# A four-stage expert kernel: gate matmuls that wait for the gelu alone, operands of the second choice in PSUM, the first up split on GpSimd, x issued first

**Trace summary.** The page is one execution under the profiler, slowest core; times in us unless marked ns, Lnnn a source line. Parts: engine busy times, 40 slices in busy tenths (PEclk is TensorE's granted clock), DMA queues, the critical chain, the costliest instruction groups (busy, mean ns, idle before and its releaser), DMA issues.

```text
span 342.7 us, 10142 instructions
## 1 busy us (share of the span) xinstructions
PE 333.8 (97%) x2490; PEld 303.0 (88%) x2490; DVE 273.9 (80%) x795; ACT 243.6 (71%) x563; POOL 199.7 (58%) x566
## 2 busy tenths in 40 slices
PE   7899999999999999999999999999999999999996
PEld 5588778889999999999999999999999999996774
DVE  5857959956779888888898888888869999985554
ACT  5556646576677777777777777775688888857773
POOL 6466547687237777777777777774365553007620
PEclk9999999999999999999999999999999999999999
DMA  7999000040000000000000000001730000000113
GB/s 248 410 425 430 24 0 3 0 99 0 2 3 0 2 0 0 0 0 0 0 0 0 0 0 0 0 0 44 162 77 0 1 2 0 0 0 4 63 64 122
DMA packets 7219, 18.71 MB, mean 55 GB/s; under 512 B 3850, under 2 KB 4234, under 8 KB 6666
## 3 DMA queue, kind: packets, MB, share of 16 engines
q1 hardware_dynamic: 6908, 18.05, 15.3%
q10 hardware_dynamic: 288, 0.39, 0.4%
HBM read 15.52 MB, written 2.92 MB: 54 GB/s over the span
## 4 chain that ended last, share of the span: by engine, by line
PE 91%; DVE 2%; issue 1%; ACT 0%; DVEq 0%; ACTq 0%
PE ps L1335 16%; PE ps L1282 10%; PE ps L1325 9%; PE ps L1326 9%; PE ps L1327 9%; PE ps L1289 5%; PE ps L1213 4%; PE ps L1215 4%; PE ps L1214 4%; PE ps L1305 3%; PE ps L1434 2%; PE ps L1244 2%; PE ps L1377 2%; PE ps L1239 2%; PE ps L1238 2%; PE ps L1316 2%
## 5 line engine op out<-in xcount | busy, mean ns | idle before, releaser
L1335 PE MATMUL ps<-hid_buf,slot_down 128*128 128x256 f32 x256 | 75.8, 379 | 0.0
L981 DVE TENSOR_TENSOR hid_buf<-ps,act_buf 128x256 f32<-128x256 f32 x142 | 56.3, 413 | 24.0 <-ACT act_buf L595 23.2
L595 ACT ACTIVATE act_buf<-ps 128x256 f32<-128x256 f32 x142 | 50.7, 378 | 15.6 <-PE ps L1327 7.8
L1325 PE MATMUL ps<-x_hi,shared_hi 128*128 128x256 f32 x128 | 48.0, 375 | 0.0
L1325 PE MATMUL ps<-x_hi,slot_hi 128*128 128x256 f32 x128 | 47.5, 371 | 0.4 <-DVE slot_lo L975 0.4
L1003 DVE SCALAR_TENSOR_TENSOR x<-ps,w_skill,x 128x32 f32 x256 | 45.4, 235 | 0.4 <-PE ps L1335 0.4
L435 POOL COPY slot_x<-arena 128x32 f32 x196 | 45.3, 279 | 0.0
L445 POOL TENSOR_TENSOR x_lo<-slot_x,x_hi 128x256 fp32r<-128x256 f32 x32 | 23.9, 747 | 36.6 <-ACT x_hi L576 36.6
L1282 PE MATMUL ps<-late,slots 128*128 (+1 forms) x304 | 41.7, 281 | 0.3 <-DVE late L1077 0.3
L492 POOL COPY late<-x (+1 forms) x148 | 25.4, 217 | 24.9 <-issue 15.8
L1335 PEld LDWEIGHTS ps<-hid_buf,slot_down 128*128 128x128 f32 x256 | 39.7, 189 | 0.2
(11 more groups left out here) (224 smaller groups left out, 887.2 us busy)
## 6 DMA issues: line engine op xcount, KB each, us to landing
skill_gu<-in_skill_gate_up_dram SPq DMA_DIRECT2D x1, 4096.0 KB, 17.0
l_w<-in_l_dram SPq DMA_DIRECT2D x1, 3092.0 KB, 28.6
skill_gu<-masked_weight SPq DMA_DIRECT2D x6, 384.0 KB
arena<-in_x_dram SPq DMA_DIRECT2D x8, 256.0 KB, 5.3
arena<-in_skill_down_dram SPq DMA_DIRECT2D x1, 2048.0 KB, 22.0
out_dram<-l_w SPq DMA_DIRECT2D x7, 256.0 KB, 2.0
masked_weight<-arena SPq DMA_DIRECT2D x1, 768.0 KB, 5.1
arena<-in_l_dram SPq DMA_DIRECT2D x1, 576.0 KB, 7.7
```

The source lines that it names most:

```text
L595: nc.scalar.activation(act_buf[:, q, :], ps[:, G_BANK + q, 0:UNIT], ACT.Gelu_apprx_tanh).then_inc(act_done, 1)
L981: V.tensor_tensor(hid_buf[:, q, :], ps[:, G_BANK + q, UNIT:2 * UNIT], act_buf[:, q, :], ALU.mult).then_inc(hid_ready, 1)
L1325: T.matmul(y, slot_hi[j][:, w], slot_x_hi[j], start=True, stop=False)
L1335: T.matmul(ps[:, Y_BANK + 1 - j, 0:KC], slot_dn[j][:, bass.ts(c, D)], hid_buf[:, c, :], start=c == 0, stop=c == C0 - 1).then_inc(dn_done, 1)
```

**Timings so far.**

| what | before |
|---|---|
| median of 3 runs | 345.64 us (345.53 to 345.72) |
| the profiled execution's own time | 344.38 us |
| its span | 342.7 us |
| granted clock of TensorE | 1.00 |
| busy share | PE 97%, DVE 80%, ACT 71%, POOL 58% |
| PE busy in 0 to 10 us | 7.44 us |
| PE busy in 10 to 43 us | 31.57 of 33.00 us |
| PE busy in 43 to 77 us | 33.91 of 34.00 us |
| landing of cond (4 KB), from its issue | 2.4 us |
| landing of the shared gate weights (256 KB), from their issue | 2.9 us |

**Computes.**

```python
# layer 0: two of 8 experts for each block (top-2 softmax weights), and a shared one
out = sum_e dense_w[:, e] * (gelu(x @ gate[e]) * (x @ up[e])) @ down[e]   # inner width 512
out = out + (gelu(x @ sh_gate) * (x @ sh_up)) @ sh_down
# layer 1: the expert with the highest score
hidden = silu(x @ W_up[e].T + b_up[e]) * (x @ W_gate[e].T + b_gate[e])    # inner width 256
out = hidden @ W_down[e].T + b_down[e]
# layer 2: a masked weight for each block, mixed by cond
out = einsum('bnt,bot->bno', x, einsum('bg,got->bot', cond, weight * mask)) + bias
# layer 3: a base product and a low-rank one, weighted by cond
out = x @ W_base.T + b_base + lora * SCALING
```

**Change tried.** Six edits. The load of x is the first on SP's queue, and cond goes on ScalarE's queue behind the shared gate weights. Two small tiles of the choice of experts (`cand` and `rest`, 128 x 8) move from SBUF into a PSUM bank. In a unit of the shared expert the gate matmuls wait for the gelu of unit s - 2, and only the up matmuls wait for the product; the gelu of a unit now waits itself for the product of unit s - 2, whose input it overwrites. The lo part of the first full tile's up weights is made by GpSimd, behind its last half-tile gather, and VectorE makes it no more; the semaphore of the two peeled tiles becomes two.

```diff
--- before.py
+++ after.py
@@ -202,7 +202,7 @@
         expert_m = temp(E)
         max1, max2, diff, expd, den = (temp(1) for _ in range(5))
         idx, chosen = temp(2), temp(2)
-        cand, flip, rest, prod = (temp(E) for _ in range(4))
+        flip, prod = temp(E), temp(E)
         iota_ps = ps[:, M_BANK, 0:NE * BT]
         banked = [2 * P + B]
 
@@ -212,6 +212,7 @@
             assert banked[0] <= BANK
             return v if dt == F32 else v.bitcast(dt)
 
+        cand, rest = in_bank(E), in_bank(E)
         onehot, smaller = temp(2 * E), temp(2 * E)
         w12 = temp(2)
         count_sb = temp(4 * E)
@@ -275,7 +276,8 @@
         hi_filled = sem("hi_filled")
         gate_filled = sem("gate_filled")
         up_filled = sem("up_filled")
-        up_filled_dve = sem("up_filled_dve")
+        first_up_filled = sem("first_up_filled")
+        second_up_filled = sem("second_up_filled")
         tile_x_rounded = sem("tile_x_rounded")
         tile_x_split = sem("tile_x_split")
         dn_filled = sem("dn_filled")
@@ -351,7 +353,6 @@
                 cols = slice(t * BANK, (t + 1) * BANK)
                 sp.dma_start(xT[:, cols], x_dram[:, cols]).then_inc(x_loaded[t], 16)
 
-            sp.dma_start(logits[:], cond).then_inc(cond_loaded, 16)
             load_x(0)
             sp.dma_start(raw_shared[:, I:GU], sh_up).then_inc(up_loaded, 16)
             sp.dma_start(raw_shared_dn, sh_dn).then_inc(down_loaded, 16)
@@ -477,6 +478,10 @@
             gather_x(0, tile_cols(pool, 0)).then_inc(x_filled, 1)
             for h in range(GR, NH):
                 gather_half(h)
+            expert, = tile_experts(pool, 0, 1)
+            pool.wait_ge(hi_filled, 1)
+            nc.gpsimd.tensor_tensor(slot_lo[0][:, up], skill_gu[:, bass.ds(expert, 1), up], slot_hi[0][:, up].bitcast(F32),
+                                    ALU.subtract).then_inc(first_up_filled, 1)
             split_tile_x(0, 0)
             gather_x(1, tile_cols(pool, 1)).then_inc(x_filled, 1)
             next_tile(1, 1, first=True)
@@ -520,6 +525,7 @@
         @block.scalar
         def _(act):
             act.dma_start(raw_shared[:, 0:I], sh_gate).then_inc(gate_loaded, 16)
+            act.dma_start(logits[:], cond).then_inc(cond_loaded, 16)
 
             def round_x(t, j):
 
@@ -536,6 +542,8 @@
 
             def gelu_shared(s, j):
                 act.wait_ge(gu_done, 2 * s + 1)
+                if s >= 2:
+                    act.wait_ge(hid_ready, 2 * s - 2)
                 nc.scalar.activation(wide_act[:, j, :], ps[:, G_BANK + 2 * j, :],
                                      ACT.Gelu_apprx_tanh).then_inc(act_done, 2)
 
@@ -1017,7 +1025,7 @@
                         dve.wait_ge(hi_filled, t + 2)
                         split_half(1 - j, gate, expert).then_inc(gate_filled, 1)
                     if c == 1 and first:
-                        split_half(1 - j, slice(I, GU), expert).then_inc(up_filled_dve, 1)
+                        split_half(1 - j, slice(I, GU), expert).then_inc(second_up_filled, 1)
                         out_half(NH - 1)
                     if c == 1 and not first:
                         cols = tile_cols(dve, t - 1)
@@ -1049,8 +1057,6 @@
                     if u == 10:
                         dve.wait_ge(hi_filled, 1)
                         split_half(0, gate, expert).then_inc(gate_filled, 1)
-                    if u == 12:
-                        split_half(0, slice(I, GU), expert).then_inc(up_filled_dve, 1)
 
 
             dve.wait_ge(skills_loaded, 32)
@@ -1247,12 +1253,13 @@
             def unit_shared(s):
 
                 t, c = divmod(s, C0)
-                pe.wait_ge(hid_ready, 2 * s - 2)
+                pe.wait_ge(act_done, 2 * s - 2)
                 if c == 0:
                     pe.wait_ge(x_split, t + 1)
                 gate_or_up(ps[:, G_BANK + 2 * (c % 2), :], c * P, t % 2)
                 if s >= 3:
                     down_shared_lo(s - 3)
+                pe.wait_ge(hid_ready, 2 * s - 2)
                 gate_or_up(ps[:, G_BANK + 2 * (c % 2) + 1, :], I + c * P, t % 2)
                 if s == 2:
                     pe.wait_ge(down_split, 1)
@@ -1339,7 +1346,7 @@
                 pe.wait_ge(tile_x_split, t + 1)
                 pe.wait_ge(gate_filled, t + 1)
                 if peeled:
-                    pe.wait_ge(up_filled_dve, t + 1)
+                    pe.wait_ge(second_up_filled if t else first_up_filled, 1)
                 else:
                     pe.wait_ge(up_filled, t - 1)
                 for c in range(C0):
```

**After the run.** Run time stayed within half a per cent, up by 0.42%.

The change made the kernel slower: 346.25 us (median of 20 runs) against 344.44 us (median of 20 runs of the kernel before, on the same chips); ratio 1.0042, 95% interval 1.0032 to 1.0051. I had forecast 343.1 us, and 342.3 to 344.4. The kernel before has two levels: 13 of its 20 runs took 344.3 to 344.7 us, seven took 345.5 to 345.9. The three runs ahead of the prediction, whose median of 345.64 us the forecast was counted from, were all of the upper level; the profiled one (344.38) is of the lower.

What follows compares the result with a forecast made beforehand. TensorE, busy 97% of the span, was taken to set the time, so only its stops pay: +0.6 (start) - 2.6 (shared stage) - 0.5 (first full tile) = -2.5 us, giving 343.1 us, between 342.3 and 344.4.

Steps and rivals of the forecast that it cites:

- Step 1, the start: Start of the kernel: cond on ScalarE's queue behind the gate weights delays the first real matmul by 0.4 to 0.9, say 0.6 us.
- Step 2, the shared stage: Shared expert: TensorE's stops shrink by nearly 1.6 us (third product), 0.35 (at 9.86) and 0.85 (four smaller); 2.6 taken of 2.8.
- Step 3, the first full tile: Before 96.29 us: GpSimd has the up split ready early, so 0.5 us of TensorE's 0.57 us stop goes.
- The way to the other side: Cond over 1.5 us later and new VectorE holds cutting the shared-stage gain under 1 us: 346.4 us; chance of slower 0.03.

**Why the prediction was wrong.**

**The main cause.** The change as a whole took the kernel from 344.44 to 346.25 us, and the cause is one of its edits, the order of the loads. cond, 4 KB of router scores, was moved from the head of SP's queue to ScalarE's queue, behind 256 KB of gate weights, while x went out first on SP's. It arrived 2.5 us later (5.85 instead of 3.33 us), and since the choice of the first expert, the exponential and the rounding of x stand in one line behind it, TensorE's first real matmul came at 8.59 instead of 6.05 us. TensorE idled for 3.16 us in that wait and was then granted half its clock for about 3 us, which cost another 1.3. With the old order of the loads alone put back, the changed kernel took 342.40 instead of 346.25 us; with the new order alone put into the kernel before, that took 348.1 instead of 344.4 us (its lower level).

**Where the time went**, by the start of the same matmul in the traces, in us against the kernel before:

| matmul | before | changed kernel | changed, cond first again |
|---|---|---|---|
| first real one | 6.05 | +2.54 | -0.01 |
| gate of unit 2 | 9.86 | +3.51 | -0.36 |
| gate of unit 4 | 15.48 | +1.82 | -2.01 |
| up of unit 4 | 16.52 | +1.89 | -1.91 |
| second one after the table placement | 45.46 | +1.71 | -2.09 |
| up of the last shared unit | 75.11 | +2.15 | -1.65 |
| first full tile | 96.29 | +1.50 | -2.30 |
| end of the span | 342.7 | +1.9 | -2.0 |

The gate matmul of unit 2 in the timelines of the kernel before, of the changed kernel and of the changed kernel with cond first:

```profile
9.86 0.50 PE L1213 MATMUL ps<-x_hi,shared_hi 128*128 128x512 f32 x1 [0.19 <-DVE hid_buf L893]
...
13.37 0.39 PE L1219 MATMUL ps<-x_hi,shared_hi 128*128 128x512 f32 x1
...
9.50 0.39 PE L1219 MATMUL ps<-x_hi,shared_hi 128*128 128x512 f32 x1
```

For the changed kernel the sum is +2.5 for the late start, +1.3 for the clock, -1.7 for the shared stage, -0.65 for the first full tile and +0.4 given back behind it.

**Step 1, the start: right direction, a quarter of the right size. This is the step that failed.** The prediction priced the late cond at +0.6 us; it was +2.5, and the clock that it put at nothing added 1.3. I had seen that cond, not x, releases the first matmul, and that it would stand behind the gate weights. I priced that from two landing times of the kernel before (cond at 3.27, gate weights at 3.77 us) and took 0.6 us, at most 0.9. But those landings belong to the old order. In the new one, with x issued at the same moment as the gate weights and not 0.44 us after them, the gate weights themselves landed at 4.9 instead of 3.8 us, and cond came 0.9 us after them. With cond ahead of the gate weights on the same queue it still came at 4.53 us: the place behind the gate weights is 1.3 us of the delay. The other 1.2 stay even at the head of ScalarE's queue; whether they come from x beside it, from the queue or from the loads that follow at once, no run separates. The Trainium skill, "DMA: Bandwidth & Descriptors", section "Queues, rings and completion order", says that each DMA engine takes turns between the queues it has work for, a packet at a time. The traces are compatible with that and show no more: cond was late with nothing ahead of it on its own queue, and in the changed kernel 4 KB took 4.5 us from its issue where the 256 KB of gate weights took 4.0. No run here separates the turns from the rest of the latency.

**What the forecast left out: the clock.** The sum moved PE's start and let it run at full pace from there. In the changed kernel the granted clock was 0.50 from 10 to 12 us, and from the first real matmul to the gate of unit 2 it took 4.78 us, against 3.46 with cond first: 1.3 us. With 14 instead of 8 warming matmuls and the loads in the new order, eight runs of ten took about 344.9 us, 1.35 below the changed kernel. The Trainium skill, "TensorE: Matmul & The Clock Gate", section "What's actually happening", describes half clock as the state of an engine that is not kept busy; by that rule, the trace agrees: full clock after the warming, half of it after 3.16 us without work. The length of the stop alone does not decide it: in one run a stop of 0.6 us was followed by half clock, in another one of 0.7 us was not.

**Step 2, the shared stage: mechanism right, size 1.65 us instead of 2.6.** The prediction let the gate matmuls run on the gelu alone while the third product came earlier. With cond first, the stop at unit 2 gave 0.36 us (forecast 0.35) and the gate matmuls of unit 4 another 1.65 (forecast 1.6). What failed is the assumption that the rest stays as it was. The third product ended at 14.56 us, but the up matmuls were ready at 14.40, so PE stopped there after all, and again for the low part of its hidden tile: 0.6 us between them, of which the kernel before had lost 0.1 as well, against about 0.5 won from stops at 34 to 42 us. The stop at 51 us (0.36) was won, but PE lost 0.8 us more than before on the way to the last unit, most of it at three places from 58 to 63 us. There a cast of VectorE had run against GpSimd. In the kernel before the two started together, and GpSimd was the one that waited (timeline of the kernel before, 57 to 62 us):

```profile
57.98 1.84 POOL L419 TENSOR_TENSOR hid_lo<-hid_buf,hid_hi 128x512 fp32r<-128x512 f32 x1 [0.47 <-ACT hid_hi L555]
57.98 0.68 DVE L962 CAST arena<-arena 128x1024 bf16<-128x1024 f32 x1
```

In the changed kernel with cond first GpSimd was 0.25 us ahead, and VectorE waited (its timeline, 56 to 62 us):

```profile
55.66 1.48 POOL L421 TENSOR_TENSOR hid_lo<-hid_buf,hid_hi 128x512 fp32r<-128x512 f32 x1 [0.23 <-ACT hid_hi L563]
...
55.91 1.78 DVE L970 CAST arena<-arena 128x1024 bf16<-128x1024 f32 x1
...
57.79 0.69 DVE L901 TENSOR_TENSOR hid_buf<-ps,act_buf 128x512 f32<-128x512 f32 x1
...
58.53 0.50 PE L1219 MATMUL ps<-x_hi,shared_hi 128*128 128x512 f32 x1
```

The cast takes 1.78 instead of 0.68 us, the product behind it ends at 58.48, and PE's up matmuls start at 58.53. The changed kernel has the same pair (1.79 us) and the same 0.8. With cond first and the gate matmuls waiting for the product again, GpSimd and the cast started together once more, the cast took 0.68 us and the three stops were gone. So the stops come and go with the order of these two; the cast alone was not moved. The Trainium skill, "SBUF — State Buffer", sections "SBUF: two separate sides" and "Who interferes with whom", states that VectorE and GpSimd share a pair of ports which whoever starts first holds for the whole instruction, and that an operation of VectorE with at most one SBUF input stays clear of it outside its fast modes; by that rule, the trace agrees, in the cast that lost by 0.25 us and in the second choice, whose first operation took 1.25 us with both inputs in SBUF and 0.22 with one in PSUM, each time while GpSimd was at work. The cast has one input only; that it ran in a fast mode is likely, as it passed 1,024 columns in 0.68 us where the products took 0.69 for 512.

Of the two edits that aimed at unit 4, neither does it alone. With cond first, letting the gate matmuls wait for the product again cost 0.9 us, and putting the operands back into SBUF 0.9 to 1.1: the one lets PE begin unit 4 without the product, the other has the product there when the up matmuls ask for it.

**Step 3, the first full tile: right, about half of it kept.** The prediction gave 0.5 us for the up split moved to GpSimd. The stop before the tile went from 0.57 to nothing, and its start gained 0.65 us over the last shared unit (from -1.65 to -2.30). At the end of the span 2.0 were left, so some 0.3 were given back behind it.

**The way to the other side came near the number, by luck.** I had written that cond landing over 1.5 us later, together with a gain of under 1 us in the shared stage, would make 346.4 us, and gave being slower 3 in 100. The time was 346.25. Its first half came true: cond was 2.5 us late. Its second did not: the gain in the shared stage was about 1.7 in either order of loads, and the clock, which I had not thought of, took most of that gain away. The number was also counted from 345.64 us, the upper level, where 20 runs gave 344.44; and its own bounds (1.5 later, 1 gained, 0.5 for the tile) sum to 345.6, not 346.4. From 344.44 the forecast of -2.5 us would have been 341.9. The chance was far too low because both prices of the start rested on landings measured under another order.

**What to carry to other kernels.**

Ask of every small load what waits for it and issue it first, not behind a large one: 4 KB behind 256 KB on the other queue came 2.5 us later and cost 3.85 us in the end, and at the head of that queue, with x issued at the same moment, it still came 1.2 us later. A landing time read from a trace holds for that order of loads alone; when a load is moved beside others, bound it by the slowest of them, and try the order by itself before it is bundled with edits that gain. And price an idle stretch of TensorE twice, as the wait and as the slower clock that may follow.

**What the runs showed of the hardware.**

- After idle stretches at the start of 1.85, 2.17 and 3.16 us TensorE ran at 0.43 us instead of 0.23 us per 512-column matmul for about 3 us, which cost about 1.3 us. One run had it after a stop of 0.6 us only; others of about the same stop (0.63 and 0.71 us) did not.
- That is a likely reason for the two levels, 1.0 to 1.3 us apart, that most of these kernels show. Two traced runs of an upper level had the half clock at the start (the changed kernel with 14 warming matmuls, and the one with cond first and the operands in SBUF); three traced runs of a lower level (the kernel before, the changed one with cond first, and the latter with the gate matmuls waiting for the product again) had none. No upper-level run of the kernel before was traced, so for that kernel it stays open.
- The printed clock can miss this: a stretch with starts 0.43 us apart had a granted clock of 1.00 in its row, and six of the 20 runs of the changed kernel reported a mean of 0.999 or more, with times (346.1 to 346.6 us) like those of the runs that reported 0.990 to 0.995.
- When VectorE and GpSimd work on SBUF at once, the order of their starts decides which one waits: the cast took 0.68 us when the two started together (GpSimd's split then 1.84 instead of 1.29) and 1.78 us when GpSimd was 0.25 us ahead. An engine that runs earlier can so meet a hold that it used to win.
